# Search keys stored expert-major with tiles innermost, and the count matmul behind the third output tile

**Trace summary.** How to read it: one execution, slowest core, us unless ns; L and a number is a source line. 1 busy time by engine, 2 the same in 40 slices (tenths; PEclk the granted TensorE clock), 3 DMA queues, 4 the chain that set the end, 5 groups by cost and what they waited for, 6 DMA issues and landing times.

```text
span 370.9 us, 5708 instructions
## 1 busy us (share of the span) xinstructions
PE 316.8 (85%) x1790; PEld 245.8 (66%) x1790; DVE 241.6 (65%) x590; ACT 212.4 (57%) x419; POOL 223.8 (60%) x237
## 2 busy tenths in 40 slices
PE   1036988999999989976889979979999999999995
PEld 0034866767867767643667757757878888888884
DVE  6912155358757656654499898884167787787793
ACT  1202243336545444456977758757779688788860
POOL 7787777777777710012475777757746648474561
PEclk9998889599999997998999999989999999999998
DMA  5552212112111200000000010200634203820003
GB/s 121 167 158 50 54 47 58 50 50 52 50 50 50 57 16 2 1 3 0 0 2 0 16 43 0 57 1 2 243 132 171 57 0 108 316 86 0 0 2 113
DMA packets 14504, 22.10 MB, mean 60 GB/s; under 512 B 2897, under 2 KB 10578, under 8 KB 13394
## 3 DMA queue, kind: packets, MB, share of 16 engines
q1 hardware_dynamic: 11410, 15.53, 12.7%
q0 software_dynamic: 3072, 6.30, 6.7%
HBM read 20.70 MB, written 1.11 MB: 59 GB/s over the span
## 4 chain that ended last, share of the span: by engine, by line
PE 46%; POOL 23%; DVE 10%; issue 10%; ACT 7%; DMA 2%; DVEq 0%; ACTq 0%; POOLq 0%
POOL arena L410 21%; PE psum L1171 12%; PE psum L1172 11%; PE psum L1173 11%; DVE cnt L908 2%; PE psum L1110 2%; ACT psum L613 2%; PE psum L1068 2%; DVE ge L901 2%; DMA arena<-in_table,index 2%; ACT hid_hi L606 2%; ACT hid L613 1%; POOL hid_lo L455 1%; PE psum L1128 1%; DVE hid_lo L858 1%
## 5 line engine op out<-in xcount | busy, mean ns | idle before, releaser
L410 POOL DMA_INDIRECT arena<-in_table,index x96 | 95.9, 999 | 29.7 <-issue 28.3
L858 DVE TENSOR_TENSOR hid_lo<-psum,hid_hi 128x512 fp32r<-128x512 f32 x96 | 62.9, 686 | 43.5 <-ACT psum L613 43.4
L606 ACT ACTIVATE hid_hi<-psum,b_e 128x512 fp32r<-128x512 f32 x80 | 55.8, 697 | 17.1 <-PE psum L1173 16.8
L613 ACT ACTIVATE psum<-psum,b_e 128x512 f32<-128x512 f32 x96 | 63.0, 670 | 0.0
L1171 PE MATMUL psum<-x_hi,w_hi 128*128 128x512 f32 x128 | 52.2, 408 | 2.2 <-DVE hid_lo L858 1.0
L1171 PE MATMUL psum<-hid_hi,w_hi 128*128 128x512 f32 x128 | 52.3, 409 | 0.0
L1172 PE MATMUL psum<-hid_hi,w_lo 128*128 128x512 f32 x128 | 51.1, 399 | 0.0
L1173 PE MATMUL psum<-hid_lo,w_hi 128*128 128x512 f32 x128 | 50.8, 397 | 0.0
L1172 PE MATMUL psum<-x_hi,w_lo 128*128 128x512 f32 x128 | 50.6, 396 | 0.0
L1173 PE MATMUL psum<-x_lo,w_hi 128*128 128x512 f32 x128 | 50.5, 395 | 0.0
L1068 PE MATMUL psum<-arena 128*128 128x128 f32 x192 | 30.1, 319 | 20.2 <-DMA arena<-in_table,index 20.2
(11 more groups left out here) (171 smaller groups left out, 539.9 us busy)
## 6 DMA issues: line engine op xcount, KB each, us to landing
w_bc<-weights_scratch SPq DMA_DIRECT2D x8, 1024.0 KB, 8.2
w_in<-in_w SPq DMA_DIRECT2D x18, 256.0 KB, 3.2
arena<-in_table,index POOLq DMA_INDIRECT x96, 2.5
out<-w_bc SPq DMA_DIRECT2D x4, 256.0 KB, 2.3
w_bc<-in_x_flat SPq DMA_DIRECT2D x1, 512.0 KB, 5.7
w_bc<-weights_scratch SPq DMA_DIRECT2D x1, 256.0 KB, 4.5
win_i<-in_windows SPq DMA_DIRECT2D x1, 64.0 KB, 1.9
encb<-in_enc_byte_t SPq DMA_DIRECT2D x1, 64.0 KB
```

The source lines that it names most:

```text
L410: nc.gpsimd.indirect_dma_start(rows[:, n % 2, a * NG + k, :], None, table, bass.IndirectOffsetOnAxis(ap=index[:, n * HALVES + a, k:k + 1], ...
L606: nc.scalar.activation(hid_hi[:, c % 2, f, :], ps_hid[f], ACT.Gelu, bias=bias)
L613: nc.scalar.activation(g, ps_hid[f], ACT.Gelu, bias=bias).then_inc(gelu_ready[f], 1)
L858: V.tensor_tensor(hid_lo[:, c % 2, f, :], ps_hid[f], hid_hi[:, c % 2, f, :].bitcast(F32), ALU.subtract)\
```

**Old kernel.**

- time, median of 3 runs: 372.62 us (371.1 to 374.38)
- profiled execution: its own time, span: 372.6 us, 370.9 us
- busy TensorE matmul (PE), VectorE (DVE): 316.8 us (85%), 241.6 us (65%)
- busy ScalarE (ACT), GpSimd (POOL): 212.4 us (57%), 223.8 us (60%)
- mean granted TensorE clock: 0.951
- search steps 2 to 11, first to last comparison: 184.4 to 241.4 us
- start of one 512-column matmul to the next, full clock: 0.23 us

**Task.**

```python
x_flat = x.reshape(N, Dd)                      # N = 2048 tokens
logits = x_flat @ Wr                           # 8 experts
probs = jax.nn.softmax(logits, axis=0)         # over the tokens
vals, idx = jax.lax.top_k(probs.T, C)          # each expert takes C = 1024 tokens
selected = x_flat[idx]
h = jax.nn.gelu(jnp.einsum('ecd,edf->ecf', selected, W1) + b1[:, None, :], approximate=False)
out_e = jnp.einsum('ecf,efd->ecd', h, W2) + b2[:, None, :]
weighted = vals[..., None] * out_e
output = jnp.zeros_like(x_flat).at[idx.reshape(-1)].add(weighted.reshape(-1, Dd))
```

**Patch.**

`key`, `ge` and `gt` are stored as partition x expert x tile instead of partition x tile x expert, so that the sums over tiles read 16 neighbouring elements instead of 16 elements that lie 8 apart. The key is turned on its copy out of PSUM. `eq` and what follows from it keep tiles first. In `output` the search's instructions on TensorE (count matmul, ties, transpose of the weights) are issued behind the third tile, `ORDER[2]`, instead of behind the first.

```diff
--- before.py
+++ after.py
@@ -115,15 +115,15 @@
         neg_mx = sb("neg_mx", [EXPERTS, 1])
         esum = sb("esum", [EXPERTS, 1])
         rsum = sb("rsum", [EXPERTS, 1])
-        key = sb("key", [P, TILES, EXPERTS])
-        ge = sb("ge", [P, CANDS, TILES, EXPERTS], BF16)
+        key = sb("key", [P, EXPERTS, TILES])
+        ge = sb("ge", [P, CANDS, EXPERTS, TILES], BF16)
         cnt = sb("cnt", [P, CANDS, EXPERTS], BF16)
         hit = sb("hit", [P, CANDS, EXPERTS])
         digit = sb("digit", [P, EXPERTS], I32)
         digits = sb("digits", [P, CANDS], I32)
         thr = sb("thr", [P, EXPERTS], I32)
         cand = sb("cand", [P, CANDS, EXPERTS], I32)
-        gt = sb("gt", [P, TILES, EXPERTS])
+        gt = sb("gt", [P, EXPERTS, TILES])
         eq = sb("eq", [P, TILES, EXPERTS])
         eq_bf = sb("eq_bf", [P, TILES, EXPERTS], BF16)
         eq_cum = sb("eq_cum", [P, 2, TILES, EXPERTS])
@@ -899,13 +899,13 @@
             def count_candidates():
 
                 V.tensor_tensor(
-                    ge[:].rearrange("p j t e -> p j (t e)").rearrange("p j (t e) -> p j t e", e=EXPERTS),
-                    key[:].unsqueeze(1).to_broadcast([P, CANDS, TILES, EXPERTS]),
-                    cand[:].bitcast(F32).unsqueeze(2).to_broadcast([P, CANDS, TILES, EXPERTS]),
+                    ge[:],
+                    key[:].unsqueeze(1).to_broadcast([P, CANDS, EXPERTS, TILES]),
+                    cand[:].bitcast(F32).unsqueeze(3).to_broadcast([P, CANDS, EXPERTS, TILES]),
                     ALU.is_ge).then_inc(link.sem, 1)
                 dve.wait_ge(link.sem, link.next())
                 with nc.allow_low_precision("counts of at most 16"):
-                    V.tensor_reduce(cnt[:], ge[:].rearrange("p j t e -> p j e t"), AX.X, ALU.add)\
+                    V.tensor_reduce(cnt[:], ge[:], AX.X, ALU.add)\
                         .then_inc(s["cnt_ready"], 1)
 
             def take_digit(n, place):
@@ -929,13 +929,15 @@
 
 
             def count_ties():
-                thr_f = over_tiles(thr[:].bitcast(F32))
-                V.tensor_tensor(eq_bf[:], key[:], thr_f, ALU.is_equal)
-                V.tensor_tensor(eq[:], key[:], thr_f, ALU.is_equal)
-                V.tensor_tensor(gt[:], key[:], thr_f, ALU.is_gt).then_inc(link.sem, 1)
+                thr_f = thr[:].bitcast(F32)
+                key_te = key[:].rearrange("p e t -> p t e")
+                V.tensor_tensor(eq_bf[:], key_te, over_tiles(thr_f), ALU.is_equal)
+                V.tensor_tensor(eq[:], key_te, over_tiles(thr_f), ALU.is_equal)
+                V.tensor_tensor(gt[:], key[:], thr_f.unsqueeze(2).to_broadcast([P, EXPERTS, TILES]), ALU.is_gt)\
+                    .then_inc(link.sem, 1)
                 dve.wait_ge(link.sem, link.next())
                 with nc.allow_low_precision("counts of at most 16"):
-                    V.tensor_reduce(cnt[:, 0, :], gt[:].rearrange("p t e -> p e t"), AX.X, ALU.add)\
+                    V.tensor_reduce(cnt[:, 0, :], gt[:], AX.X, ALU.add)\
                         .then_inc(s["cnt_ready"], 1)
                 src = eq
                 for n, sh in enumerate((1, 2, 4, 8)):
@@ -956,9 +958,11 @@
                 dve.wait_ge(link.sem, link.next())
                 V.tensor_tensor(chosen[:], chosen[:], eq[:], ALU.mult).then_inc(link.sem, 1)
                 dve.wait_ge(link.sem, link.next())
-                V.tensor_tensor(chosen[:], chosen[:], gt[:], ALU.add).then_inc(link.sem, 1)
+                V.tensor_tensor(chosen[:], chosen[:], gt[:].rearrange("p e t -> p t e"), ALU.add)\
+                    .then_inc(link.sem, 1)
                 dve.wait_ge(link.sem, link.next())
-                V.tensor_tensor(w_tok[:].rearrange("p e t -> p t e"), chosen[:], key[:], ALU.mult).then_inc(s["w_ready"], 1)
+                V.tensor_tensor(w_tok[:], chosen[:].rearrange("p t e -> p e t"), key[:], ALU.mult)\
+                    .then_inc(s["w_ready"], 1)
 
 
             def weigh_output(k, c, par, e):
@@ -1012,7 +1016,7 @@
                             split_first(k, c)
                         if isinstance(i, int) and k == KEY_STEP:
                             dve.wait_ge(s["key_mm"], 1)
-                            V.tensor_copy(key[:].rearrange("p t e -> p (t e)"), ps_key)\
+                            V.tensor_copy(key[:], ps_key.rearrange("p (t e) -> p e t", e=EXPERTS))\
                                 .then_inc(s["key_ready"], 1)
                             dve.wait_ge(s["key_ready"], 1)
                         if isinstance(i, int):
@@ -1283,7 +1287,7 @@
                     ins = products(ps_out[c % 2], w2_hi[:, par, f, :], w2_lo[:, par, f, :],
                                    hid_hi[:, c % 2, f, :], hid_lo[:, c % 2, f, :],
                                    f == ORDER[0], f == ORDER[-1])
-                    if f == ORDER[0] and searching is not None:
+                    if f == ORDER[2] and searching is not None:
                         routing(searching)
                 ins.then_inc(s["oe_mm"], 1)
```

**Predicted.** TensorE was taken to bound the search. From 372.6 us, 6 of waits for the counts, 1 of shorter stalls and about 1 of slow clock were taken off: 364.5 us, range 361.5 to 368.

**Effect.** New time over old: 0.9895, so faster.

The changed kernel takes 368.55 us (median of 20 runs, 365.56 to 372.57), beside 371.96 us of the kernel before (20 runs, 369.68 to 375.62): a ratio of 0.9895, 95% interval 0.9865 to 0.9925. It is faster by about 1%, where 2% was forecast.

A forecast was written before the change was run, and what follows sets the result against it.

The forecast's parts named there:

- two savings: In each search step, the later count matmul gives 1.4 us and the quicker reduction 0.7, so about 6 of 6.4 us go.
- a fixed part of 0.13 us: In VectorE's reduction, about 0.13 us does not depend on layout; the rest halves per element, 1.77 to 1.06 us.
- the step behind the search: Behind the search TensorE has few waits, so the gain should last to the end.
- The clock term: After the last 2.3 us wait, some ten matmuls start 0.42 us apart, not 0.23; without it about 1.4 us may go.
- the later matmul does not hold VectorE back: In a search step VectorE still splits two hidden tiles before reading the counts, so the 1.4 us delay fits.
- the gain lasts to the end: Behind the search TensorE has few waits, so the time saved should remain to the kernel's end.
- The strongest way to slower: In the search VectorE's chain ends last, each step paying 1.4 us: 14 less 7 from the reduction, 379.6 us; slower 0.04.

**Why the prediction was right in kind and wrong in size.**

The forecast was 364.5 us, range 361.5 to 368, from 372.6; the kernel takes 368.55 us, ratio 0.9895 (0.9865 to 0.9925) to the kernel before. The way was right, the gain half as large: 8.1 us were forecast, and a ratio of 0.9895 is 3.9.

**The main cause of the outcome.** Most of the gain comes from the placement: with the count matmul moved alone the kernel has 0.9923 of the time of before (0.9880 to 0.9966), with the layout alone 1.0002 (0.9964 to 1.0041). TensorE has six more matmuls, 1.40 us, to run before it needs the counts. What kept the gain at 1% is that VectorE and GpSimd hold each other up: an instruction of one stands until an instruction of the other ends. With GpSimd's split of the hidden tiles cut to 64 of 512 columns during the search, and VectorE's code unchanged, the shift of 7 integers that prepares the next candidates falls from 0.92 us in the mean to 0.16, the ten comparisons of all keys from 12.8 us to 10.9, TensorE's waits for the search go to nothing, and the time is 363.81 us, 0.9719 of the kernel before (0.9648 to 0.9791).

**The step that failed** is the one that set two savings, 1.4 us from the later matmul and 0.7 from the quicker reduction, together 2.1 us, against waits of at most 2.3, and took about 6 of the 6.4 us as gone. Six matmuls do take 1.40 us, and the reduction did fall by 0.68 us a step, 1.769 to 1.086 us. That was estimated from one small pair of reductions at 1.06; the working as it is told, with a fixed part of 0.13 us, gives 1.01, and no row shows that part. But the sum took VectorE's other operations at their old durations. Once VectorE was done sooner with the reduction, its next SBUF operation in most steps fell earlier into a GpSimd subtraction of 1.3 us and stood until that ended: the ten shifts grew from 4.3 to 9.2 us and the comparisons from 11.5 to 12.8, together 6.2 us, beside 6.8 that the reductions gave. The waits for the counts fell from 6.4 to 2.7 us, not to 0.4; with the placement alone they fell only to 4.6, so the 1.4 us did not come off each long wait there either. The two waits of 2.3 us were themselves behind such holds: in the step ahead of each, the instruction that makes the new candidates took 1.31 us instead of 0.22 and the comparison 1.39 to 1.40 instead of 1.09. The prediction put them down to the reduction.

**The term that was missing** is the step behind the search, of which the prediction said only that TensorE has few waits there. In it TensorE used to come 2.3 us after VectorE had finished ranking the ties (251.92 against 249.62 us); with the search quicker, and two of VectorE's small operations there, a comparison and a copy, held for 1.33 and 1.13 us instead of 0.29 and 0.18, TensorE waits 2.4 us: from the reading of the last counts to the end of the ranking VectorE takes 6.24 us instead of 3.81. Of TensorE's 6.4 us of waits in the search only 1.3 were taken away on balance (2.7 + 2.4 = 5.1 stay). From the first comparison to the transpose of the token weights the traces gained 3.5 us, with the transpose's new place counted in; beyond these 1.3 us they are, by estimate, about 0.9 us of short stalls at steps that used to come 5.77 to 5.95 us apart and now 5.68, and 1.4 us of clock.

**The clock term** held in these two traces, but not for its reason. Before, TensorE stood idle for 2.31 us until 244.66 us, and 0.9 us later matmuls were 0.43 us apart instead of 0.23, for seven matmuls and not for ten; the mean grant from 245 to 250 us was 0.66, between the levels of 1.2 and 2.4 GHz. In the same trace a wait of 2.29 us, until 218.90, left the clock at 1.00. After the change TensorE stands idle for 2.36 us at the ties, and with the ten shifts taken out of the search for 2.72, and the clock stays at 1.00 both times. With the layout alone it stood idle for 2.79 us there, and the clock fell behind it. The rows are stretch, us, busy engines, granted clock, DMA share and GB/s, first before, then with the layout alone:

```profile
245.00:250.00 5.00, 5.00 (x16) 3.96 (x15) 4.31 (x20) 1.42 (x3) 0.86 (x1) 0.66 0.00 0
```

```profile
250.26:257.59 7.33, 7.33 (x27) 5.82 (x28) 2.48 (x7) 3.27 (x6) 1.70 (x2) 0.77 0.01 2
```

One wait may or may not cost the 1.4 us; a long wait stayed, and that it did not cost the clock in the profiled execution is luck as far as these traces show.

**What held:** that the later matmul does not hold VectorE back. In the step with the least to spare (counts at 190.65 us) VectorE read them 1.1 us later, behind both of its splits of hidden tiles. That the gain lasts to the end held too: from the transpose of the token weights to the end both traces take 111.8 us, when the six matmuls that now run ahead of the transpose are left out of both. **The strongest way to slower**, a VectorE chain that ends last and pays the 1.4 us in every step, did not come: six of the nine intervals between count matmuls are 5.67 to 5.69 us, TensorE's own pace.

**What comes nearer to the forecast.** With the ten shifts taken out of the search and their results written beforehand, TensorE's matmuls had no wait for the counts at all in the changed kernel; it took 366.80 us, a ratio of 0.9797 (0.9728 to 0.9865) to the kernel before and 0.985 by the medians. So the waits for the counts go, as the sum had it, once there is no shift to be held up; the wait behind the search (2.7 us) stays, and 364.5 us were not reached.

The Trainium skill states the rule ("SBUF — State Buffer", section "Who interferes with whom"): a VectorE instruction with two SBUF inputs, or a copy or scalar operation in a mode that uses both ports, and a GpSimd instruction that reads SBUF exclude each other for a whole instruction, and "Issue order, not op shape, decides who blocks". The trace agrees: a held shift of 7 or copy of 16 elements ends 0.03 us behind the end of a GpSimd instruction, the candidates (56 elements) 0.07, a comparison of 128 elements 0.15 and one of 896 elements 0.95, while the splits, with one input in PSUM, kept 0.69 us and the reductions 1.09 us beside GpSimd's work. Whether the shift and the copies run in such a mode, no run here shows. By that rule alone nothing says which operations will meet; that came from the times at which each engine is released.

**What to carry to other kernels.**

When one operation of a VectorE chain is made quicker, lay the rest of the chain beside GpSimd's instructions at the new times, and count up to one GpSimd instruction (1.3 us here) for each operation that may meet one; a chain can give back nearly all it gained while its list of waits shows nothing. Ask of the wait itself what lengthened the chain ahead of it: here held operations did, and not only the reduction that was made quicker. Give a consumer independent work ahead of its wait first: moving the count matmul behind six others brought 0.8% where 6.8 us less of reduction alone brought nothing. Take tiny operations with known results out of such a chain, and look at the step behind the loop for the wait that comes next.

**What was not expected of the hardware.**

A VectorE instruction of 7 elements took up to 1.29 us (0.16 when GpSimd was nearly idle), and it appears as a busy engine, not as a waiting one. The hold goes both ways: behind a long `ge` GpSimd's cast took 1.47 us instead of 0.62. And alike idle times of TensorE had unlike clocks behind them: after 2.31 and 2.79 us of waiting the grant fell, after 2.29, 2.36 and 2.72 us it did not.
